# Opening of a four-layer gated cross-attention kernel: context, key weights and value weights loaded in a different order, half of the context turned between the first key tiles

### What does this kernel compute?

```python
x = x + tanh(g_xattn[0]) * _L0_xattn_ref(_layernorm(x), ctx, ctx, mask, wq, wk, wv, wo, 0)

def _L0_xattn_ref(query, key, value, mask, wq, wk, wv, wo, pos):
    q = (query @ wq).reshape(bs, sq, 32, 128).transpose((0, 2, 1, 3))
    k = (key @ wk).reshape(bs, sk, 8, 1, 128)      # repeated for 4 query heads each
    v = (value @ wv).reshape(bs, sk, 8, 1, 128)
    q = _apply_rope(q, pos)
    k = _apply_rope(k, pos)
    raw = einsum('bhqd,bhkd->bhqk', q, k) / sqrt(128)
    attn = softmax(raw + mask)
    out = einsum('bhqk,bhkd->bhqd', attn, v)
    return out.transpose((0, 2, 1, 3)).reshape(bs, sq, 32 * 128) @ wo
```

### What does the change do?

The context is loaded in two halves, the first ahead of the key weights, the second behind the value weights. The key weights come in two loads. TensorE turns only the first half (4 tiles) before the projection; the turns of tiles 4 to 7 stand ahead of key tiles 1, 2 and 3 and behind tile 3, and use banks 6 and 7. ScalarE and VectorE write the parts of these turned tiles behind their own work for key tiles 0 to 3. The low parts of the value weights are shared between GpSimd (blocks 0 and 2) and VectorE (1 and 3). The statistics of x follow key tile 1 on VectorE, their power follows tile 1 on GpSimd, and the normalisation follows tile 3. The mask is loaded behind the query weights and negated behind the whole projection. The tables of the rope are issued ahead of the gates. Tiles 0 to 3 of the projection are written out instead of looped.

The diff, with one line of context and without the renaming of semaphores:

```diff
@@ -318,9 +319,8 @@
         nibble = r.take("nibble", [P, NC, D // 2], I32)
-        ctx_nat = Region(after_ctx).take("ctx_nat", [P, NX, D], F32)
+        ctx_nat = [Region(after_ctx + b * 40960).take("ctx_nat", [P, NC, D], F32) for b in range(B)]
         ld_mask = sem("ld_mask")
-        mask_ready = sem("mask_ready")
         ld_rope = sem("ld_rope")
@@ -518,19 +517,24 @@
 
-        def load_attention(sp, a, m, w, after, afterwards=lambda: None):
+        def load_attention(sp, a, m, w, after, afterwards=lambda: None, later=lambda: None):
 
...
             for x in range(2):
-                sp.dma_start(m.stage_kv[x], w["kv"[x]].rearrange("(c p) n -> p c n", p=P))\
-                    .then_inc((s.ld_k, s.ld_v)[x], 16)
+                halves = w["kv"[x]].rearrange("(c p) n -> p c n", p=P)
+                if a is A0 and x == 0:
+                    sp.dma_start(m.stage_kv[0][:, 0:2], halves[:, 0:2]).then_inc(s.ld_k, 16)
+                    sp.dma_start(m.stage_kv[0][:, 2:4], halves[:, 2:4]).then_inc(ld_k2, 16)
+                else:
+                    sp.dma_start(m.stage_kv[x], halves).then_inc((s.ld_k, s.ld_v)[x], 16)
             afterwards()
...
             sp.dma_start(m.stage, query_weights(w, 0)).then_inc(s.ld_w, 16)
+            later()
             sp.wait_ge(s.cv_lo, 4)
@@ -573,10 +577,14 @@
         def _(sp):
-            sp.dma_start(ctx_nat, dram_rows(T["ctx"].rearrange("b s d -> (b s) d"))).then_inc(ld_ctx, 16)
+            def opening(b):
+                sp.dma_start(ctx_nat[b], dram_rows(T["ctx"][b])).then_inc(ld_ctx[b], 16)
 
             def rest():
+                opening(1)
                 sp.dma_start(X, dram_rows(T["x"].rearrange("b s d -> (b s) d"))).then_inc(ld_x, 16)
+
+            def mask():
                 sp.dma_start(negmask, dram_rows(T["mask"].rearrange("b s k -> (b s) k"))).then_inc(ld_mask, 16)
@@ -585,7 +593,7 @@
             weights0 = {k: T["x0_w" + k] for k in "qkvo"}
-            load_attention(sp, A0, M0, weights0, lambda: None, rest)
+            load_attention(sp, A0, M0, weights0, lambda: opening(0), rest, mask)
             turn_probabilities(sp, A0, M0, S0, weights0, packed_weights)
@@ -649,9 +657,13 @@
 
+        def turn_bank(n):
+
+            return (BANK_O if NC <= n < NX else BANK_T) + n % 2
+
         def pe_turn(pe, n, src, ready):
 
-            bank = BANK_T + n % 2
+            bank = turn_bank(n)
             if n >= 2:
@@ -715,12 +727,20 @@
 
-            pe.wait_ge(xt_hi, NX)
-            pe.wait_ge(xt_lo, NX)
+            pe.wait_ge(xt_hi, NC if a is A0 else NX)
+            pe.wait_ge(xt_lo, NC if a is A0 else NX)
             pe.wait_ge(s.cv_khi, NC)
...
             tile(ctxT, 0, 0, True)
-            with pe.Fori(1, SPANS[2][0]) as t:
+            if a is A0:
+                pe.wait_ge(ld_ctx[1], 16)
+                for t in range(1, NC):
+                    pe_turn(pe, NC + t - 1, ctx_nat[1][:, t - 1, :], lambda: None)
+                    tile(ctxT, t, t, False)
+                pe_turn(pe, NX - 1, ctx_nat[1][:, NC - 1, :], lambda: None)
+                pe.wait_ge(xt_hi, NX)
+                pe.wait_ge(xt_lo, NX)
+            with pe.Fori(NC if a is A0 else 1, SPANS[2][0]) as t:
                 tile(ctxT, t, t, False)
@@ -992,9 +1012,9 @@
             pe.wait_ge(ident_ready, 1)
-            pe.wait_ge(ld_ctx, 16)
-            for n in range(NX):
-                pe_turn(pe, n, ctx_nat[:, n, :], lambda: None)
+            pe.wait_ge(ld_ctx[0], 16)
+            for n in range(NC):
+                pe_turn(pe, n, ctx_nat[0][:, n, :], lambda: None)
             pe_project(pe, A0, M0)
@@ -1111,7 +1131,7 @@
             act.activation(dst[0][:, :, col:col + P],
-                           PS[:, BANK_T + n % 2, :].rearrange("p (c k) -> p c k", c=NC), ACT.Copy).then_inc(xt_hi, 1)
+                           PS[:, turn_bank(n), :].rearrange("p (c k) -> p c k", c=NC), ACT.Copy).then_inc(xt_hi, 1)
 
@@ -1135,6 +1155,8 @@
                 for c in range(NC):
+                    if m is M0 and x == 0 and c == 2:
+                        act.wait_ge(ld_k2, 16)
                     act.activation(m.wkv[x][0][:, c, :], m.stage_kv[x][:, c, :], ACT.Copy).then_inc(done, 1)
@@ -1165,8 +1187,15 @@
                     act_norm(act, a.sub)
-                with act.Fori(start, end) as n:
-                    tile(n)
+                first = start
+                if a is A0 and start < NC:
+                    first = min(end, NC)
+                    for n in range(start, first):
+                        tile(n)
+                        act_turned(act, NC + n, ctxT, (NC + n) * P)
+                if first < end:
+                    with act.Fori(first, end) as n:
+                        tile(n)
                 if then is not None:
@@ -1311,15 +1340,15 @@
             act.dma_start(ident, T["ident"]).then_inc(ld_const, 16)
+            act.dma_start(cosT, T["cos"].rearrange("(t p) d -> p t d", p=P)).then_inc(ld_rope, 16)
+            act.dma_start(sinT, T["sin"].rearrange("(t p) d -> p t d", p=P)).then_inc(ld_rope, 16)
             act.dma_start(gate_raw[:, 0:4], T["gx"].partition_broadcast(P)).then_inc(ld_gate, 16)
             act.dma_start(gate_raw[:, 4:8], T["gf"].partition_broadcast(P)).then_inc(ld_gate, 16)
-            act.dma_start(cosT, T["cos"].rearrange("(t p) d -> p t d", p=P)).then_inc(ld_rope, 16)
-            act.dma_start(sinT, T["sin"].rearrange("(t p) d -> p t d", p=P)).then_inc(ld_rope, 16)
             act.wait_ge(ld_const, 16)
             act.activation(ident16, ident, ACT.Copy).then_inc(ident_ready, 1)
-            for n in range(NX):
+            for n in range(NC):
                 act_turned(act, n, ctxT, n * P)
-            act.wait_ge(const_ready, 5)
+            act.wait_ge(const_ready, 6)
             act_kv_weights(act, M0)
@@ -1396,7 +1425,7 @@
             hi, lo = ((m.s.cv_khi, m.s.cv_klo), (m.s.cv_vhi, m.s.cv_vlo))[which]
-            for c in range(NC):
+            for c in range(0, NC, 2 if m is M0 else 1):
                 pool.wait_ge(hi, c + 1)
@@ -1420,9 +1449,15 @@
 
+            if a is A0:
+                tile(0)
+                tile(1)
+                pool_norm(pool, 0)
+                tile(2)
             for start, end, then in SPANS:
-                with pool.Fori(start, end) as n:
-                    tile(n)
+                if a is A3 or start:
+                    with pool.Fori(start, end) as n:
+                        tile(n)
                 if then is not None:
@@ -1532,10 +1567,9 @@
             pool.memset(minus_magic, -MAGIC).then_inc(const_ready, 1)
-            pool.memset(onesm, 1.0).then_inc(ones_ready, 1)
-            pool.wait_ge(const_ready, 5)
+            pool.memset(onesm, 1.0).then_inc(const_ready, 1)
+            pool.wait_ge(const_ready, 6)
             pool_kv_weights(pool, M0, 1)
-            pool_norm(pool, 0)
             pool_project(pool, A0, M0)
@@ -1580,7 +1614,7 @@
             dve.wait_ge(xt_hi, n + 1)
-            dve.tensor_tensor(dst[1][:, :, col:col + P], PS[:, BANK_T + n % 2, :].rearrange("p (c k) -> p c k", c=NC),
+            dve.tensor_tensor(dst[1][:, :, col:col + P], PS[:, turn_bank(n), :].rearrange("p (c k) -> p c k", c=NC),
                               dst[0][:, :, col:col + P], ALU.subtract).then_inc(xt_lo, 1)
@@ -1591,7 +1625,7 @@
 
-        def dve_stats(dve, s, meanwhile=None, first=0):
+        def dve_variance(dve, s, meanwhile=None, first=0):
             if s:
@@ -1603,6 +1637,9 @@
                 meanwhile(dve)
+
+        def dve_stats(dve, s, meanwhile=None, first=0):
+            dve_variance(dve, s, meanwhile, first)
             dve.wait_ge(ln_rstd, s + 1)
@@ -1646,13 +1683,21 @@
 
+        def dve_value_weights(dve, m):
+
+            s = m.s
+            for c in range(1, NC, 2):
+                dve.wait_ge(s.cv_vhi, c + 1)
+                dve.tensor_tensor(m.wkv[1][1][:, c, :], m.stage_kv[1][:, c, :], m.wkv[1][0][:, c, :], ALU.subtract)\
+                    .then_inc(s.cv_vlo, 1)
+
         def dve_project(dve, a, m):
...
                     if a is A0:
-                        pos = dve.snap(n % (SK // P))
+                        pos = n % (SK // P) if isinstance(n, int) else dve.snap(n % (SK // P))
                         dve.wait_ge(s.kv_mm, 4 * n + 1 + k)
@@ -1669,10 +1714,20 @@
 
+            if a is A0:
+                dve_value_weights(dve, m)
+                for n in range(NC):
+                    tile(n)
+                    dve_turned(dve, NC + n, ctxT, (NC + n) * P)
+                    if n == 1:
+                        dve.wait_ge(ld_x, 16)
+                        dve_variance(dve, 0)
+                    if n == 2:
+                        dve.wait_ge(ln_rstd, 1)
             dve.wait_ge(s.cv_vlo, NC)
...
                 dve_normed(dve, m.xn[t], t)
-            with dve.Fori(0, SPANS[2][0]) as n:
+            with dve.Fori(NC if a is A0 else 0, SPANS[2][0]) as n:
                 tile(n)
@@ -2019,17 +2074,14 @@
```

(19 more changed lines are left out.)

### What does the profiler show before the change?

One profiled execution on the slowest core, in us unless ns is written; L12 is line 12 of the kernel. 1 busy time (PEld: TensorE's weight loads), 2 busy tenths in 40 slices (PEclk: granted clock), 3 DMA queues, 4 the chain that ended last, 5 costly groups with the idle time before them and its releaser, 6 DMA issues.

```text
span 1492.8 us, 23093 instructions
## 1 busy us (share of the span) xinstructions
PE 1327.4 (89%) x7050; PEld 681.3 (46%) x7050; DVE 1052.7 (71%) x1997; ACT 700.1 (47%) x1702; POOL 696.3 (47%) x703
## 2 busy tenths in 40 slices
PE   4889799999999747768878998979999999999978
PEld 2444344444444323436655444434455555455444
DVE  3543788888888776768877433348888887878855
ACT  3231445445454332457778444445555555555432
POOL 2232567667666260113323432236665665665531
PEclk9999899999999976779999999989999999999999
DMA  6000476676675440500002000008867767776850
GB/s 243 27 32 25 92 151 121 145 154 126 148 155 112 88 108 1 226 0 2 0 1 113 29 28 29 0 13 180 155 136 174 153 135 173 144 150 131 173 100 29
DMA packets 380014, 149.30 MB, mean 100 GB/s; under 512 B 352121, under 2 KB 353785, under 8 KB 379442
## 3 DMA queue, kind: packets, MB, share of 16 engines
q1 hardware_dynamic: 378466, 147.96, 44.4%
q10 hardware_dynamic: 1488, 0.59, 0.1%
HBM read 63.58 MB, written 1.05 MB: 43 GB/s over the span
## 4 chain that ended last, share of the span: by engine, by line
PE 66%; DVE 12%; issue 8%; ACT 5%; POOL 4%; DMA 3%; SPq 1%; DVEq 0%; ACTq 0%; POOLq 0%
PE PS L643 13%; PE PS L644 13%; PE PS L645 13%; PE PS L844 9%; PE PS L859 6%; DVE arena L1757 3%; PE PS L865 2%; DVE arena L1741 2%; PE PS L660 2%; POOL arena L1388 2%; POOL arena L1459 1%; PE PS L808 1%; PE PS L691 1%; DMA arena<-ctx 1%; PE PS L899 1%
## 5 line engine op out<-in xcount | busy, mean ns | idle before, releaser
L643 PE MATMUL PS<-arena 128*128 128x512 f16 (+6 forms) x1164 | 434.9, 375 | 50.2 <-DVE arena L1891 12.4
L644 PE MATMUL PS<-arena 128*128 128x512 f16 (+6 forms) x1164 | 434.3, 375 | 0.0
L645 PE MATMUL PS<-arena 128*128 128x512 f16 (+6 forms) x1164 | 433.7, 374 | 0.0
L1459 POOL TENSOR_SCALAR arena<-arena 128x512 f16<-128x512 f32 (+1 forms) x256 | 280.7, 1097 | 178.5 <-DVE arena L1750 173.5
L1757 DVE SCALAR_TENSOR_TENSOR arena<-arena 128x512 f16<-128x512 f32 (+1 forms) x256 | 273.3, 1068 | 13.8 <-POOL arena L1459 13.1
L844 PE MATMUL PS<-arena 128*128 128x512 f16 x960 | 237.0, 379 | 3.7 <-DMA arena<-arena 3.5
L1235 ACT ACTIVATE arena<-PS,arena 128x768 f32<-128x768 f32 (+1 forms) x192 | 159.0, 828 | 168.7 <-DVE arena L1741 104.8
L1388 POOL TENSOR_TENSOR arena<-arena 128x512 f16<-128x512 f32 (+3 forms) x159 | 198.6, 1261 | 76.8 <-ACT arena L1138 44.8
L643 PEld LDWEIGHTS PS<-arena 128*128 128x128 f16 (+3 forms) x1164 | 117.4, 101 | 187.8 <-issue 55.0
L1741 DVE TENSOR_REDUCE arena<-PS 128x1 f32<-128x768 f32 (+1 forms) x192 | 165.1, 860 | 48.1 <-PE PS L645 47.3
L645 PEld LDWEIGHTS PS<-arena 128*128 128x128 f16 (+3 forms) x1164 | 117.2, 101 | 128.6 <-issue 15.0
(11 more groups left out here) (195 smaller groups left out, 1736.3 us busy)
## 6 DMA issues: line engine op xcount, KB each, us to landing
arena<-x_wq SPq DMA_DIRECT2D x16, 1024.0 KB, 5.9
arena<-x_wo SPq DMA_DIRECT2D x16, 1024.0 KB, 6.3
arena<-ctx SPq DMA_DIRECT2D x2, 2048.0 KB, 10.1
arena<-x_wk SPq DMA_DIRECT2D x2, 2048.0 KB, 11.8
arena<-x_wv SPq DMA_DIRECT2D x2, 2048.0 KB, 17.3
arena<-arena SPq DMA_TRANSPOSE x256, 3.7
arena<-f_up SPq DMA_DIRECT2D x1, 4096.0 KB, 14.5
arena<-f_down SPq DMA_DIRECT2D x1, 4096.0 KB, 25.2
```

What stands on the lines that cost most here:

```text
L643: pe.matmul(ps, lh, rh, start=first, stop=False)
L644: pe.matmul(ps, lh, rl, start=False, stop=False)
L645: return pe.matmul(ps, ll, rh, start=False, stop=last)
L1459: pool.tensor_scalar(m.split[:, h, 0, :], s.prob[:, prob_ring(a, k), :], inv[:, k % 4:k % 4 + 1], 1.0, ALU.mult, ALU.mult).then_inc(s.prob ...
```

### How fast was the old version?

| what | us |
| --- | --- |
| time, median of 3 runs (1491.63 to 1495.27) | 1491.97 |
| the profiled execution: its own time | 1494.8 |
| the profiled execution: its span | 1492.8 |
| TensorE busy (share of the span) | 1327.4 (89%) |
| share of the chain of waits: TensorE, VectorE, ScalarE | 66%, 12%, 5% |
| key products of tile 0 on TensorE, start | 27.75 |
| one 128x512 matmul to the next in tile 0, until 33.25 and from there to 38.35 | 0.43, then 0.22 |
| the same after the wait that ends at 43.24, until 46.78 and from there | 0.43, then 0.22 |
| one tile to the next, tiles 2 to 5 | 11.2 |
| statistics of x on VectorE (27.52): four rows, their sum, the last operation | 2.47, 0.38, 1.27 |
| negation of the mask on VectorE (36.84) | 1.23 |
| last low part of a query unit on VectorE (156.99), and start of its first work for the attention | 0.75, 157.66 |

### Did it help?

The edit saved 0.74% of the run time.

The changed kernel takes 1481.49 us, the median of 1480.36 to 1486.68, where the kernel before took 1493.62 beside it: a ratio of 0.9926, 95% interval 0.9903 to 0.9949. A second comparison gave 1482.62 against 1493.51, 0.9935 (0.9915 to 0.9956). The ratio is taken from all runs of both kernels and is not the quotient of the two medians. The gain is 11.1 and 9.7 us by the ratios, 12.1 and 10.9 us by the medians: 10 to 12 us. The profiled execution took 1486.68 us, the slowest of the four.

The account below looks back on a forecast made before the run. The prediction took the opening to be bound by TensorE's successive waits until tile 0 ended at 48.1 us, then by TensorE at 11.2 us a tile. Gain 15.6 - 4.6 = 11.0 us: 1481 us expected, between 1476 and 1487.

Parts of the forecast that it names:

- The earlier keys: Opening: key weight conversions and low parts end near 17.6 us, where key products began at 27.75; products take 8 us.
- The value weights: Opening: split between GpSimd (2.2 us a chunk) and VectorE (1.16 us), ready near 25.7 us.
- Tile 0: First key tile: ends near 32.4 us instead of 48.1, rope and turn hidden behind value products; 15.6 us less.
- The stop behind tile 1: Key tiles: statistics (4.2 us of VectorE) behind tile 1 delay tile 2's rope past its first value product, about 1.3 us lost.
- the way in which it might be lost: Tiles 0 to 3: loaded VectorE and ScalarE cause four stops of 1.3 + 1.8 us, leaving about 1493 us.
- The mask: Between projection and attention: the mask's 1.2 us of work moves there on VectorE, giving back 1.3 us.
- The sum: Whole kernel: 15.6 us gained less 4.6 given back makes 11.0 us, with nothing behind the opening free to absorb it.
- 2.0 for the turns: Key tiles: four context turns move between them and give back 2.0 us at full clock.

### Why was the prediction right, and where its steps missed?

**Outcome.** Forecast were 1481 us (1476 to 1487) from a kernel of 1491.97; measured were 1481.49 beside 1493.62, and 1482.62 beside 1493.51 in a second comparison: 11.1 and 9.7 us less by the ratios, 12.1 and 10.9 by the medians.

**The main cause** is that work left the way to the first rope, together with an earlier start of the turns; it is not the half of the context that is turned between the key tiles. In the kernel before, the first rope on VectorE stood behind the splits of the value weights on GpSimd (until 35.8 us), the power of the statistics on the same engine, the negation of the mask and the normalisation, and started at 40.0 us although its key product was there at 33.1. The timelines of GpSimd and VectorE in that kernel:

```profile
35.79 1.02 POOL L1385 TENSOR_TENSOR arena<-arena 128x4 f32<-128x4 f32 x1
...
36.84 1.23 DVE L2028 TENSOR_SCALAR arena<-arena 128x2048 f32<-128x2048 f32 x1 [5.14 <-POOL arena L1385]
38.17 1.92 DVE L1613 TENSOR_SCALAR arena<-arena 128x512 f32<-128x512 f32 x4
40.00 0.68 DVE L1629 TENSOR_TENSOR arena<-PS,arena 128x512 f32<-128x512 f32 x1
```

The prediction had the statistics themselves behind the splits. They were over at 31.7 us; it was their power, in the first of these rows, that came behind. Moving statistics, mask and normalisation alone, with nothing else changed, took the end of key tile 0 from 48.1 to 42.2 us and the time from 1493.51 to 1487.73 us (ratio 0.9967, that is 4.9 us). The load of the context in two halves alone, all eight turns still first, took it to 44.6 us and the time to 1490.76 (0.9982): the keys began 4.4 us earlier, but the same row of work held the rope. With both of these, the key load in two, the mask loaded late and the value parts shared, but the whole context loaded and turned first, the kernel took 1480.67 us (0.9913, interval 0.9898 to 0.9929), no more than the whole change (0.9926 and 0.9935). That kernel ends tile 0 11.6 us earlier than the kernel before, of which the two parts alone bring 5.9 and 3.5; the other 2.2 us belong to the rest of the change and what the parts do for each other, and were not taken apart. From the other side, the changed kernel with the statistics, their power and the normalisation put back ahead of the first rope took 1488.37 us (0.9957) and ended tile 0 at 41.1 us.

**The earlier keys: right in size, not in worth.** The prediction put the key products at 17.6 us instead of 27.75; the trace shows 17.8 and, in a second profile, 18.0. It counted the whole chain up to the end of tile 0 as the gain of all parts together and did not ask what each brought. Turning the second half later starts the keys 5.1 us earlier than with all turns first (18.0 against 23.1) and ends tile 0 3.4 us earlier (33.1 against 36.6). But tiles 1 to 5 then take 60.3 us instead of 56.2: four turns of 0.44 us each, 1.8 us, and 2.4 us between the last turn and the first product of tile 4. Net at the end of tile 5: 93.4 against 92.7 us, nothing gained. The key products themselves took 7.2 us, not 8.

**The value weights: mis-sized.** The prediction took 2.2 us a chunk on GpSimd and 1.16 on VectorE, side by side, and had them ready at 25.7 us. They were ready at 27.0. The operations of the two engines in the changed kernel, those of GpSimd first (shortest, median, longest in ns; start of the first and the last):

```profile
L1417 POOL TENSOR_TENSOR arena<-arena x2: 2131/2618/3106, 20.7 to 22.8; 128x1024 f16<-128x1024 f32 x2
```

```profile
L1691 DVE TENSOR_TENSOR arena<-arena x2: 2305/2722/3139, 21.6 to 23.8; 128x1024 f16<-128x1024 f32 x2
```

GpSimd's first chunk runs from 20.7 to 22.8 us. VectorE's first, begun at 21.6, ends at 23.9, 1.1 us behind that; GpSimd's second ends at 25.9, 2.0 us behind this; VectorE's second at 27.0, again 1.1 us later. They ran in turn, not together. With all four chunks on VectorE they took 4.63 us, the last was ready at 25.4 us, and the stop of 2.1 us behind the key products was gone. The Trainium skill states such a rule in "SBUF — State Buffer", section "Who interferes with whom": a VectorE instruction with two SBUF inputs contends with a GpSimd instruction that reads SBUF, and the one that comes second waits for the whole of the first. By that rule the trace agrees: 2305 ns (VectorE's first) and 3106 ns (GpSimd's second) are, within 0.1 us, what was left of the other's chunk plus 1.16 and 2.1 us.

**Tile 0: 32.4 forecast.** Measured were 35.0 us in one profile and 33.1 in the other. The first has matmuls every 0.43 us, at a granted clock of 0.50, the lower of the two levels (1.2 GHz), from 28.4 to 31.0 us behind the stop of 2.1 us; the second has a stop of 1.7 us and 0.22 us throughout. In the second, the value products began 1.2 us later than forecast, and they and the turns between them took 6.2 us instead of the 6.7 of the prediction, which makes 0.7 us. Most of the other 1.9 us in the first came from a fall of the clock that one execution had and the other had not. (48.1 less the forecast 32.4 is 15.7 us, where the prediction's sum has 15.6.)

**The stop behind tile 1: not there.** The prediction took off 1.3 us for the statistics, which were to delay the rope of tile 2. VectorE's timeline in the changed kernel:

```profile
48.76 2.46 DVE L1632 BATCH_NORM_STATS2 arena<-arena 128x6 f32<-128x512 f32 x4
...
51.67 0.17 DVE L1637 TENSOR_SCALAR arena<-arena 128x4 f32<-128x4 f32 x1
51.75 0.68 DVE L1666 TENSOR_TENSOR arena<-PS,arena 128x512 f32<-128x512 f32 x1
```

The statistics took 3.0 us, not 4.2: the last operation, which had taken 1.27 us in the kernel before while GpSimd was splitting the value weights, took 0.17 here, where GpSimd was idle. The rope started at 51.75, its turn was wanted at 54.9, and tiles 1 and 2 both took 11.67 us.

**The stop ahead of tile 4: missing in the sum.** The last of the turned tiles comes behind tile 3, with nothing between it and the wait for its two parts. ScalarE and VectorE first finish their work for tile 3, and TensorE stands still for 2.2 us, 70.4 to 72.7. With this turn moved ahead of tile 3 the kernel took 1478.18 us (0.9873) and its tile 7 ended 2.6 us earlier than in the second profile. The prediction priced such stops only in the way in which it might be lost, four of them with a fall of the clock; one came.

**The mask: right in size.** Its negation now stands between the projection and the first work of the attention, 1.22 us, which starts 1.92 us behind the start of the last low part instead of 0.67. The seventh of that first work starts 12.7 us behind it instead of 11.6, so VectorE is 1.1 us later where 1.3 were forecast. TensorE's first long wait in the attention, which ends at 168.3 us before and at 162.0 in the changed kernel, shows it too, first the kernel before, then the changed one:

```profile
PE PS L643 <- POOL arena L1388: 5.8, 1, 5.8
```

```profile
PE PS L651 <- POOL arena L1417: 7.2, 1, 7.2
```

In the kernel before with only the context in two loads, which also negates the mask early, this wait is 6.3 us and ends 30.7 us behind tile 7. In every profile with the mask behind the projection it is 7.1 to 7.3 us and ends 31.5 to 31.8 us behind tile 7, so the move costs TensorE about 1 us there. In the whole rest behind tile 7, 1353 to 1357 us, this does not stand out.

**The sum: near partly by luck.** Up to the end of tile 5 the forecast is 12.3 us (15.6 less 2.0 for the turns and 1.3 for the statistics). The second profile shows 10.9: 15.0 at the end of tile 0, less 1.8 for the turns and 2.4 for the stop. The first shows 7.3, as it has the two low stretches of the clock. Less 1.1 us for the mask, the second makes 9.8 us, near the 9.7 of its ratio, but the spans of the two profiles differ by 12.4. Tiles 6 and 7 took 1.4 us more than before (33.5 against 32.1), as the matmuls of 128x512 stayed at 0.43 us for 5.5 us there instead of 2.9. Behind tile 7 the changed kernel took 2.9 us less, of which 1.7 are a low stretch that only the profile of the kernel before has. Such differences between single executions are as large as the terms that were missed. The forecast sum of 11.0 us came near because a stop that did not come (1.3 us) stood in for one that did (2.4 us), and because the first 15.6 us were only 0.6 too many in the second profile, where the first had 13.1.

### What carries over to other kernels?

Follow the chain back from the first operation that TensorE waits for behind an opening: work that has no part in it (statistics, a mask, a normalisation) but stands ahead of it on the same engine is the cheapest to move, and starting TensorE earlier is worth little while that row stands. When work is moved between the tiles of a stage that TensorE bounds, it costs its full time there, and its last piece needs a tile's worth of other work between it and the wait for it. Before work is split over VectorE and GpSimd, look in the trace for the same operation of the one while the other runs.

### What did the runs show of the hardware that I had not expected?

- Subtractions of 128x1024 with both inputs in SBUF on VectorE (1.16 us alone) and GpSimd (2.1 to 2.2 us) ran one after the other: two chunks on each took from 20.7 to 27.0 us, where VectorE alone did four in 4.63 us.
- The same stop did not always lower the clock. Ahead of tile 4 both profiles of the changed kernel have a stop of 2.2 us. Behind it the first has matmuls of 128x512 every 0.43 us for 3.6 us, the second 0.22 us from the start: 1.7 us. With the low stretch in tile 0, the two executions stand 3.6 us apart at the end of tile 5, a third of what the whole change brings.
- The load of the 2 MB context in two halves, with the order of the queue otherwise kept, let TensorE start at 6.6 us instead of 11.6; alone this was worth 2.7 us (1490.76 against 1493.51, ratio 0.9982, 0.9969 to 0.9995).
